# Dense-head attention: scores as three float32r products of rounded parts and exact rests, with two key variants split beside the gates

## What was changed

Keys are kept in two variants instead of three (far left and far right), each split in a part rounded to float32r and the rest that the rounding left. ScalarE makes the full key in a new buffer and rounds it, GpSimd subtracts. Query tiles are split in the same way, two tiles ahead. A block of scores is now the sum of three float32r products: rounded by rounded, rounded query by key rest, query rest by rounded key. The boundary between the variants lies at a multiple of 256 keys, so for a query tile's own 128 keys one far term is in the scores too, and VectorE subtracts it from the near piece. Two buffers for a later stage are allocated after the attention's.

```diff
--- before.py
+++ after.py
@@ -805,17 +805,18 @@
 class KeysAndValues:
 
 
-    def __init__(self, src, k_w, k_bias, v_w, v_bias, rel, keys, values, q_bias, scaled_q_bias):
+    def __init__(self, src, k_w, k_bias, v_w, v_bias, rel, high, low, values, q_bias, scaled_q_bias):
         self.src, self.k_w, self.k_bias, self.v_w, self.v_bias, self.rel = src, k_w, k_bias, v_w, v_bias, rel
-        self.keys, self.values, self.q_bias, self.scaled_q_bias = keys, values, q_bias, scaled_q_bias
+        self.high, self.low, self.values, self.q_bias, self.scaled_q_bias = high, low, values, q_bias, scaled_q_bias
 
     def allocate(self, nc, ctx, tag, c):
         sem = c.semaphores.of(tag + "keys_")
         self.bias = ctx.enter_context(nc.sbuf_tensor(tag + "k_biases", [P, 2], F32))
+        self.full = ctx.enter_context(nc.sbuf_tensor(tag + "full_keys", [P, 2, 2, QB], F32))
         self.k_ps = ctx.enter_context(nc.psum_tensor(tag + "k_ps", [P, 2, QB], F32))
         self.v_ps = ctx.enter_context(nc.psum_tensor(tag + "v_ps", [P, 2, QB], F32))
         self.s_bias = sem("biases_ready"); self.s_k = sem("k_ready"); self.s_v = sem("v_ready")
-        self.s_kcopy = sem("k_copied"); self.s_vcopy = sem("v_copied"); self.s_done = sem("values_ready")
+        self.s_kcopy = sem("k_copied"); self.s_high = sem("high_keys_ready"); self.s_low = sem("low_keys_ready"); self.s_vcopy = sem("v_copied"); self.s_done = sem("values_ready")
 
     def products(self, pe):
         for b in range(NB):
@@ -831,9 +832,13 @@
         cols = slice(b * QB, (b + 1) * QB)
         if b == 0: act.wait_ge(self.s_bias, 2)
         act.wait_ge(self.s_k, b + 1)
-        act.activation(self.keys[:, 0, cols], self.k_ps[:, b % 2, :], ACT.Identity, bias=self.bias[:, 0:1])
-        act.activation(self.keys[:, 2, cols], self.k_ps[:, b % 2, :], ACT.Identity, bias=self.bias[:, 1:2])
-        act.activation(self.keys[:, 1, cols], self.k_ps[:, b % 2, :], ACT.Identity, bias=self.k_bias).then_inc(self.s_kcopy, 1)
+        if b >= 2: act.wait_ge(self.s_low, 2 * (b - 1))
+        for side in range(2):
+            ins = act.activation(self.full[:, b % 2, side, :], self.k_ps[:, b % 2, :], ACT.Identity, bias=self.bias[:, side:side + 1])
+        ins.then_inc(self.s_kcopy, 1)
+        act.wait_ge(self.s_kcopy, b + 1)
+        for side in range(2):
+            act.activation(self.high[:, side, cols], self.full[:, b % 2, side, :], ACT.Copy).then_inc(self.s_high, 1)
         act.wait_ge(self.s_v, b + 1)
         act.activation(self.values[:, 4 * b:4 * b + 4, :], self.v_ps[:, b % 2, :].rearrange("p (t d) -> p t d", t=4), ACT.Copy).then_inc(self.s_vcopy, 1)
 
@@ -842,6 +847,10 @@
         pool.tensor_tensor(self.bias[:, 1:2], self.k_bias, self.rel[:, 2 * P - 1:2 * P], ALU.add).then_inc(self.s_bias, 1)
         pool.tensor_scalar(self.scaled_q_bias[:, :], self.q_bias, float(D) ** -0.5, None, ALU.mult)
         for b in range(NB):
+            cols = slice(b * QB, (b + 1) * QB)
+            for side in range(2):
+                pool.wait_ge(self.s_high, 2 * b + side + 1)
+                pool.tensor_tensor(self.low[:, side, cols], self.full[:, b % 2, side, :], self.high[:, side, cols].bitcast(F32), ALU.subtract).then_inc(self.s_low, 1)
             pool.wait_ge(self.s_vcopy, b + 1)
             piece = self.values[:, 4 * b:4 * b + 4, :]
             pool.tensor_tensor(piece, piece, self.v_bias[:, :].unsqueeze(1).to_broadcast([P, 4, D]), ALU.add).then_inc(self.s_done, 1)
@@ -1022,7 +1031,7 @@
 WINDOW = P + 2 * NEAR
 
 
-def moa_attention(nc, tag, c, keys, values, queries, near, gates, out, rel, band_dram):
+def moa_attention(nc, tag, c, high, low, values, queries, near, gates, out, rel, band_dram):
 
 
 
@@ -1043,6 +1052,8 @@
         sums = sb("sums", [P, 2, C]); total = sb("total", [P, 2]); weight = sb("weight", [P, 2])
         s_ps = ps("s_ps", [P, C, QB]); turn_ps = ps("turn_ps", [P, 2, QB]); acc = ps("acc", [P, 2, QB])
         s_scores = sem("scores_ready"); s_max = sem("piece_maxima"); s_neg = sem("negmax_ready"); s_exp = sem("probs_ready")
+        q_high = sb("q_high", [P, 2, P], F32R); q_low = sb("q_low", [P, 2, P], F32R)
+        s_qhigh = sem("high_queries_ready"); s_qlow = sem("low_queries_ready")
         staged = sb("staged", [P, 2, P])
         s_step = sem("weight_steps"); s_heads = sem("heads_weighed"); s_back = sem("heads_turned_back"); s_turn = sem("turned")
         s_copy_v = sem("turned_copied_by_vector"); s_copy_a = sem("turned_copied_by_scalar")
@@ -1053,10 +1064,10 @@
         s_zero = sem("corners_zeroed"); s_near = sem("near_ready"); s_added = sem("near_added")
         block = ctx.enter_context(nc.Block())
 
+        def parted(t): return t * P if t % 2 == 0 else (t + 1) * P
         def kinds(t, k0, k1):
-
-            cuts = [k0] + [x for x in (t * P, (t + 1) * P) if k0 < x < k1] + [k1]
-            return [(0 if a < t * P else 1 if a < (t + 1) * P else 2, a, z) for a, z in zip(cuts, cuts[1:])]
+            cuts = [k0] + [parted(t)] * (k0 < parted(t) < k1) + [k1]
+            return [(int(a >= parted(t)), a, z) for a, z in zip(cuts, cuts[1:])]
 
         def near_range(i, k):
             t, k0 = i % NT, k * QB
@@ -1084,6 +1095,10 @@
             pool.wait_ge(s_zero, 1)
             pool.memset(near[NEAR:P, :, 0:NEAR], 0.0).then_inc(s_zero, 1)
             pool.wait_ge(s_zero, 2)
+            for i in range(TILES):
+                pool.wait_ge(s_qhigh, i + 1)
+                if i >= 2: pool.wait_ge(s_scores, C * (i - 1))
+                pool.tensor_tensor(q_low[:, i % 2, :], queries[:, i // NT, i % NT * P:(i % NT + 1) * P], q_high[:, i % 2, :].bitcast(F32), ALU.subtract).then_inc(s_qlow, 1)
 
         @block.tensor
         def _(pe):
@@ -1091,10 +1106,12 @@
                 slot, t, k0 = i // NT, i % NT, k * QB
                 if i: pe.wait_ge(s_exp, C * (i - 1) + k + 1)
                 else: pe.wait_ge(s_copy, TILES - C + k + 1)
-                q = queries[:, slot, t * P:(t + 1) * P]
-
-                for which, a, z in kinds(t, k0, k0 + QB):
-                    mm = pe.matmul(s_ps[:, k, a - k0:z - k0], q, keys[:, which, a:z], start=(a == k0), stop=True, skip_group_check=True)
+                pe.wait_ge(s_qlow, i + 1)
+                for side, a, z in kinds(t, k0, k0 + QB):
+                    dst = s_ps[:, k, a - k0:z - k0]
+                    pe.matmul(dst, q_high[:, i % 2, :], high[:, side, a:z], start=True, stop=False, skip_group_check=True)
+                    pe.matmul(dst, q_high[:, i % 2, :], low[:, side, a:z], start=False, stop=False, skip_group_check=True)
+                    mm = pe.matmul(dst, q_low[:, i % 2, :], high[:, side, a:z], start=False, stop=True, skip_group_check=True)
                 mm.then_inc(s_scores, 1)
 
             def turn(i, k):
@@ -1140,14 +1157,15 @@
                 dve.wait_ge(s_load[b], 32)
                 if b == 0: dve.wait_ge(s_zero, 2)
                 for t in range(4 * b, 4 * b + 4):
-                    for rows, cols, k in ((slice(0, NEAR), slice(0, NEAR), 0), (slice(NEAR, P), slice(P + NEAR, WINDOW), 1)):
+                    middle = int(t % 2 == 0)
+                    for rows, cols, k in ((slice(0, NEAR), slice(0, NEAR), 0), (slice(0, P), slice(NEAR, P + NEAR), middle), (slice(NEAR, P), slice(P + NEAR, WINDOW), 1)):
                         dve.tensor_scalar(near[rows, t, cols], near[rows, t, cols], far[rows, t, k:k + 1], None,
                                           ALU.subtract).then_inc(s_near, 1)
             def add_near(i, k):
                 if not near_range(i, k): return
                 lo, hi = near_range(i, k)
                 w0, k0 = lo - (i % NT * P - NEAR), k * QB
-                dve.wait_ge(s_near, 8 * (i // 4 + 1))
+                dve.wait_ge(s_near, 12 * (i // 4 + 1))
                 dve.tensor_tensor(s_ps[:, k, lo - k0:hi - k0], s_ps[:, k, lo - k0:hi - k0], near[:, i, w0:w0 + hi - lo], ALU.add).then_inc(s_added, 1)
                 added[0] += 1
                 dve.wait_ge(s_added, added[0])
@@ -1198,6 +1216,9 @@
                     act.wait_ge(s_far, TILES)
                 act.activation(turned[:, k, :], turn_ps[:, k % 2, :], ACT.Copy).then_inc(s_copy_a, 1)
 
+            def high_queries(i):
+                if i >= 2: act.wait_ge(s_scores, C * (i - 1))
+                act.activation(q_high[:, i % 2, :], queries[:, i // NT, i % NT * P:(i % NT + 1) * P], ACT.Copy).then_inc(s_qhigh, 1)
             def weighed(i):
                 act.wait_ge(s_pv, C * (i + 1))
                 act.wait_ge(s_step, 3 * (i + 1))
@@ -1213,6 +1234,8 @@
                     act.wait_ge(s_store[t // 4 - 2], 16)
                     act.wait_ge(s_far, t - 4)
                 act.activation(band[:, t // 4 % 2, t % 4, :], s_ps[:, t % 4, 0:W], ACT.Copy).then_inc(s_copy, 1)
+            high_queries(0)
+            high_queries(1)
             for i in range(TILES + 1):
                 if i < TILES:
                     act.wait_ge(s_neg, i + 1)
@@ -1224,6 +1247,7 @@
```

(10 more changed lines are left out.)

## The program it belongs to

```python
def _moa(x, gate_w, q_w, q_b, k_w, k_b, v_w, v_b, o_w, o_b, rel_table):   # MAXP = 64
    S_ = x.shape[1]
    gates = _topk_gates(x @ gate_w, KA)                                   # 2 of 8
    q = (jnp.einsum('bsd,edh->bseh', x, q_w) + q_b) * HD ** (-0.5)
    k = x @ k_w + k_b
    v = x @ v_w + v_b
    scores = jnp.einsum('bqeh,bkh->beqk', q, k)
    rel_s = jnp.einsum('bqeh,rh->beqr', q, rel_table)
    pos = jnp.arange(S_)
    rel_idx = jnp.clip(pos[None, :] - pos[:, None], -MAXP, MAXP) + MAXP
    scores = scores + jnp.take_along_axis(rel_s, rel_idx[None, None], axis=-1)
    p = jax.nn.softmax(scores, axis=-1)
    ctx = jnp.einsum('beqk,bkh->bqeh', p, v)
    out = jnp.einsum('bqeh,ehd,bqe->bqd', ctx, o_w, gates)
    return out + jnp.einsum('bqe,ed->bqd', gates, o_b)
```

## The kernel as it stood

| | |
|---|---|
| time, median of 3 | 1952.86 us (1948.09 to 1957.55) |
| profiled execution | 1959.53 us, span 1957.7 us |
| busy in the span | PE 1705.1 us (87%), VectorE 1263.8 (65%), ScalarE 1040.0 (53%), GpSimd 183.4 (9%) |
| scores of the dense heads, L1097 | 352 records, 133.4 us busy |
| probabilities by values, L1114 | 1024 records, 124.8 us busy |
| turning of probabilities, L1107 | 512 records, 77.7 us busy |

### Its profile

The page is one execution under the profiler, slowest core; times in us unless marked ns, Lnnn a source line. Parts: engine busy times, 40 slices in busy tenths (PEclk is TensorE's granted clock), DMA queues, the critical chain, the costliest instruction groups (busy, mean ns, idle before and its releaser), DMA issues. The chain is left out here.

```text
span 1957.7 us, 30764 instructions
## 1 busy us (share of the span) xinstructions
PE 1705.1 (87%) x10564; PEld 792.0 (40%) x10564; DVE 1263.8 (65%) x3381; ACT 1040.0 (53%) x1734; POOL 183.4 (9%) x282
## 2 busy tenths in 40 slices
PE   5489999999897779799999989947898989985997
PEld 3222322222433342588888543322232323233664
DVE  2478989898378328655555444446898989836233
ACT  4246767677354644355555442433576767743442
POOL 0200000000100010000000340020000000010563
PEclk9678999999898869999999988966898989996998
DMA  3311111100200030500000000032111110025112
GB/s 121 91 50 37 42 42 42 42 23 24 65 1 0 1 97 1 151 1 1 1 1 1 1 0 1 1 80 60 34 45 45 44 45 23 23 71 172 39 43 91
DMA packets 60768, 80.77 MB, mean 41 GB/s; under 512 B 13472, under 2 KB 41688, under 8 KB 60312
## 3 DMA queue, kind: packets, MB, share of 16 engines
q1 hardware_dynamic: 57256, 72.12, 12.1%
q0 software_dynamic: 2496, 5.14, 1.0%
q10 hardware_dynamic: 864, 1.57, 0.3%
HBM read 45.56 MB, written 35.56 MB: 41 GB/s over the span
## 5 line engine op out<-in xcount | busy, mean ns | idle before, releaser
L375 ACT ACTIVATE att_probs<-att_s 128x1024 f32<-128x1024 f32 (+3 forms) x640 | 538.6, 900 | 314.7 <-PE att_s L413 198.5
L335 DVE TENSOR_REDUCE att_pmax<-att_p 128x1 f32<-128x512 f32 x768 | 484.5, 683 | 69.3 <-PE att_p L400 64.8
L400 PE MATMUL att_p<-kb,qb 64*128 64x512 bf16 (+3 forms) x1280 | 360.0, 382 | 47.1 <-DVE att_pmax L335 25.5
L432 PE MATMUL att_acc<-att_probs,vb 128*9 128x512 f32 (+3 forms) x2560 | 324.1, 561 | 0.0
L413 PE MATMUL att_s<-qb,kb 64*128 64x512 bf16 (+3 forms) x1280 | 277.5, 376 | 36.7 <-DMA qb<-att_turned 31.6
L400 PEld LDWEIGHTS att_p<-kb,qb 64*128 64x128 bf16 x1280 | 97.2, 95 | 411.9 <-DVE att_pmax L335 229.8
L334 DVE CUSTOM_DVE_ANT_0 att_masked<-att_p,consts 128x128 bf16<-128x128 f32 (+3 forms) x512 | 232.2, 484 | 39.7 <-PE att_p L400 38.5
L1097 PE MATMUL moa_s_ps<-keys,queries 128*128 128x512 f32 (+3 forms) x352 | 133.4, 485 | 8.0 <-ACT moa_probs L1221 6.2
L1114 PEld LDWEIGHTS moa_acc<-values,moa_turned 128*128 128x128 f32 x1024 | 121.5, 192 | 11.6 <-issue 11.0
L1114 PE MATMUL moa_acc<-values,moa_turned 128*128 128x128 f32 x1024 | 124.8, 275 | 0.0
L1221 ACT ACTIVATE moa_probs<-moa_s_ps,moa_negmax 128x512 f32<-128x512 f32 x128 | 86.2, 685 | 49.1 <-DVE moa_negmax L1187 42.7
(11 more groups left out here) (313 smaller groups left out, 2230.7 us busy)
## 6 DMA issues: line engine op xcount, KB each, us to landing
o_parts<-att_o_sb SPq DMA_DIRECT2D x62, 256.0 KB, 2.4
band<-moa_turned SPq DMA_DIRECT2D x8, 512.0 KB, 4.2
exp_w_sb<-in_L_ffn_w SPq DMA_DIRECT2D x4, 1024.0 KB, 10.2
att_strips<-o_parts SPq DMA_DIRECT2D x12, 256.0 KB, 3.5
near<-band SPq DMA_DIRECT2D x16, 192.0 KB, 3.8
kb<-k_rows SPq DMA_DIRECT2D x28, 96.0 KB
qb<-q_rows SPq DMA_DIRECT2D x28, 96.0 KB
choice_rows<-in_empty_rows SPq DMA_DIRECT2D x1, 2515.5 KB, 10.6
```

The lines of the kernel that those rows point to most:

```text
L335: else: dve.tensor_reduce(place, p1[:, bank, 0:w], AX.X, ALU.max).then_inc(s_free, 1)
L375: act.activation(probs[:, x%N_PROBS, :, 0:w], s2[:, x%2, :, 0:w], ACT.Exp).then_inc(s_exp, 1)
L400: mm = pe.matmul(p1[:, bank, 0:w], qb[head(h), u, i*P:(i+1)*P], kb[head(h), u, k0:k0+w], start=True, stop=True)
L432: mm = pe.matmul(acc[strip:strip+HD+1, f:QB], vb[:, 2*n+h, t, :], probs[:, e%N_PROBS, h, 0:w], start=(t == 0 or (t == 1 and b > 0)), stop= ...
```

## Timing with the edit

The edit hardly moved the run time (-0.46%).

| | before | after |
|---|---|---|
| median | 1953.66 us (20 runs) | 1944.24 us (20 runs) |
| ratio, 95% interval | | 0.9954 (0.9942 to 0.9967) |
| profiled execution, span | 1957.7 us | 1948.2 us |

The changed kernel is faster by 0.46% of 1953.66 us, 9.0 us (6.4 to 11.3). That is half of the forecast gain, and within the forecast range.

What follows compares the result with a forecast made beforehand. The prediction took TensorE to bound the attention's 32 query tiles; 27.5 us less from products, with about 3, 6 and 1 us given back, made -17.5 us, so 1935 us, range 1922 to 1950.

Steps and rivals of the forecast that it cites:

- 10 us given back: Around the products: about +3 us beside the gates, +6 us for the near pieces, +1 us for the first query.
- the loop is bound by TensorE and stays so: Dense-head attention, 32 query tiles: TensorE busy all 75 us, VectorE 44, ScalarE 38; sparing TensorE should shorten each tile.
- the product term: Score blocks: three short products at 0.215 us each take 0.645 us against 0.86; over 128 blocks 27.5 us less.
- weight load: Score products: cuts leave only pieces of 256 or more columns, so weight loads should stay hidden; no separate size given.
- Beside the gates: ScalarE's four key passes per block instead of three, and GpSimd's eight subtractions of about 1.27 us: about +3 us.
- the near pieces: VectorE's preparation: four wider subtractions more per batch, 0.28 us and more each, six batches before the first maximum: about +6 us.
- The first query's rest: Rounding the first query and making its rest: +1 us; later tiles' rounded queries fall into idle time.
- The rival of the forecast: Score blocks: a short product takes 0.43 us, three 1.29 against 0.86, +55 us, kernel 2018 us; chance of slower 0.18.

## Afterwards

### Why the gain was half of what was forecast

The forecast was 1935 us: 27.5 us won by cheaper products, 10 us given back around them. The kernel took 1944.24 us, ratio 0.9954 (0.9942 to 0.9967), 9.0 us won.

**The main cause of the gain: the products.** With the three products put back to one full-form product and all else of the change kept, the kernel was slower than the kernel before, ratio 1.0048 (1.0027 to 1.0069). So the products are worth 18.4 us and not 27.5, and all else costs 9.4 us; the gain came out at half because the products brought two thirds of what was forecast. In the steady part of the main loop TensorE was busy without a gap in both kernels (75 of 75 us), so what it was spared per tile (8.88 us before, 8.23 to 8.27 after) came off the time. That step of the forecast, that the loop is bound by TensorE and stays so, was right for 29 of the 32 tiles.

**The step that failed: the size of the product term.** The forecast took a float32r product of 512 columns at the 0.215 us of a bf16 product. In the loop a block of three products with the turn behind it takes 1.13 to 1.15 us, against 1.30 before and 1.08 with the parts held in bf16. So a block is spared about 0.16 us and not 0.215; over 128 blocks that is 7 us less. With the parts in bf16, the same waits and as many weight loads, the products ran at the rate assumed (1938.36 us, ratio 0.9920), so the loss belongs to the float32r form and not to having three products. Whether it is the product itself or its weight load (0.19 us in its records, 0.10 in bf16), which the forecast held to stay hidden, these runs don't show.

**A smaller part of the same term: three tiles which TensorE does not bound.** The forecast counted 128 blocks, all on the path. The first maximum comes 119.3 us after the gates' first product with short products and 119.4 with full-form ones, so in tile 0 they spare nothing. In the first two steps of the loop VectorE prepares the last two near batches ahead of its maxima, and the step is as long as that chain: 10.51 us from tile 0 to 1 with short products, 10.67 us with full-form ones. There the products spare 0.16 us per tile instead of the 0.86 of the sum. In these three tiles 2.3 us of the sum are lost, in the other 116 blocks 6.4 us at 0.055 each: together 8.7 of the 9.1 us that the product term fell short.

**What is given back: right in sum (10 us forecast, 9.4 measured, 5.3 to 13.5), but by luck, as its parts were wrong.**

- Beside the gates the forecast had 3 us, for ScalarE's fourth pass and GpSimd's subtractions, and nothing for a delay of VectorE. The gate rows came 4.6 us later. 2.8 us of it came from GpSimd's eight subtractions: they held up VectorE's small copies (1.25 us instead of 0.17) on the chain to the gate rows, and with these subtractions moved to the next stage the copies were short and the rows came 2.8 us earlier. The other 1.8 us stayed: ScalarE ends its work on keys and values that much later than before (22.4 us after the gates' first product instead of 20.6), as the fourth pass would make it. The trace of the kernel before already showed such a delay: a cast of 128x32 took 1.25 us beside one GpSimd addition of 1.27 us, and 0.17 us where it met none. The Trainium skill, "SBUF — State Buffer", section "Who interferes with whom", says that VectorE and GpSimd share a pair of SBUF ports, which a copy can take too, and that one of them holds it for a whole instruction while the other waits; the trace agrees, 1.25 us being about as long as one GpSimd subtraction (1.31). The moved subtractions did not make the kernel measurably faster (1945.73 us): TensorE's filling products, started earlier, ran longer at the lower clock (6.2 us instead of 4.9), and the step from tile 0 to tile 1 grew by 1.0 us.
- For the near pieces the forecast had 6 us ahead of the first maximum. A batch grew by 0.77 us, not by the 1.1 us and more that four operations at 0.28 us make. Left out, the four operations gave 2.6 us at the first maximum and 0.77 to 0.79 us in each of the next two tiles, which the forecast did not have: about 4 us in all by the traces. The times agree with it (1940.43 us, ratio 0.9934, 0.9910 to 0.9957) but don't show it by themselves, as the interval overlaps that of the changed kernel.
- The first query's rest cost nothing: TensorE waited 3.6 us for it, but VectorE was busy with the near batches until past the first scores, and its first maximum followed them at once.

**The rival of the forecast**, a short product at the rate of half a full-form product (0.43 us), did not come: 0.43 us is what a product of 512 columns takes while the granted clock is 0.50, and at full clock it is 0.23.

### What to carry to other kernels

Splitting a full-form float32 product into three short ones paid here where TensorE bounds the loop, but count the short form by its own measured pitch (here about 0.235 us for 512 columns) and not by that of bf16; with a gain of a quarter at best, a tenth on each product takes a good part of it. Count it only in the tiles that TensorE bounds, and look at the loop's first tiles one by one. Before giving GpSimd a filler job beside a chain of small VectorE operations, look in the trace whether such operations of VectorE already take longer beside GpSimd (here a copy of 0.17 us took 1.25, and a pair of multiplications of two operands 1.56 instead of 0.49): a job that is off the critical path by its own engine can still lie on it through the other.

### What the runs showed of the hardware

The tenth on the float32r product appears only at full clock. In the first tile of the changed kernel, at half clock, the products of 512 columns follow each other after 0.42 to 0.43 us, twice the 0.215 us at which the products held in bf16 follow each other at full clock; the view of windows gives the clock, the timeline the products:

```profile
809.20:813.40 4.20, 4.20 (x11) 2.97 (x9) 3.85 (x21) 0.00 (x0) 0.00 (x0) 0.50 0.81 244
```

```profile
809.26 0.63 PE L1114 MATMUL moa_s_ps<-high_keys,moa_q_low 128*128 128x512 f32 x1
809.69 0.63 PE L1112 MATMUL moa_s_ps<-high_keys,moa_q_high 128*128 128x512 f32 x1
810.12 0.63 PE L1113 MATMUL moa_s_ps<-low_keys,moa_q_high 128*128 128x512 f32 x1
```

At full clock products of 256 columns follow each other after 0.11 to 0.13 us, so nothing like one whole weight load (0.19 us in its records) lies between products. The excess is thus not a whole weight load; whether a part of one shows through, these runs can't say.

The full form takes 0.86 us for 512 columns, four times a bf16 product. The Trainium skill, "FP8 and Floating Point Precision", section "TensorE Precision Notes", puts true float32 at four passes through the array, and the trace agrees.
